# Four weight loads and three weight scalings moved to later places in a two-layer transformer kernel

## The chip, the cores and the metric

The kernel runs on the 8 cores of one Trainium2 chip. Each core works on 4 of 32 sequences and runs the same program; no core waits for another. The metric is the device time in microseconds (us) of the slowest core, as the median of several executions.

The engines of a core, by the names that the profile uses: PE (TensorE, matrix products; PEld is its loading of weights), DVE (VectorE), ACT (ScalarE), POOL (GpSimd) and SP (SyncE, which here issues all DMA transfers). Each engine runs its own instruction list in order. Semaphores join the lists.

## The reference

The input is 32 sequences of 256 tokens with 128 channels, all float32. Two layers are applied, each with attention and a feed-forward part beside each other:

```python
xn = layernorm(x)
x = x + attention0(xn) + ffn0(xn)
xn = layernorm(x)
x = x + attention1(xn) + ffn1(xn)
```

- attention0: 16 heads of 8 channels in a window of 128 tokens, a second attention over 64 pooled "latent" positions, a sigmoid gate that mixes the two, and an output projection.
- ffn0: one 128x128 matrix with ternary weights. Its input is clipped at a bound that depends on the largest normalized value of the *whole* input, over all 32 sequences. So each core reads all of `x`.
- attention1: 16 heads with a hyperbolic distance: scores are minus the squared arccosh of an inner product, with a causal mask.
- ffn1: five ternary matrices with a scale for each output channel:

```python
h = silu(tlin(x, w1_w, w1_s)) * tlin(x, w2_w, w2_s)
h = gelu(tlin(h, h1_w, h1_s))          # 512 x 512
h = gelu(tlin(h, h2_w, h2_s))          # 512 x 512
return tlin(h, w3_w, w3_s)             # tlin: (x @ w.T) * s
```

## The kernel before, in words

The five engine programs are written by hand as lists of calls (`@block.sync`, `@block.vector`, `@block.gpsimd`, `@block.scalar`, `@block.tensor`). The place of a call in its list is the order of execution; no planner stands behind it. The argument `s` is the sequence (0 to 3) of the core, `n` mostly one of six 1024-column units of scores.

**The opening.** All of `x` comes in four chunks of 1 MB (`px`, in the tiles `zc` and `zs`), each treated as two halves. A half is normalized (`half_normed`, 8 tensor_scalar on DVE, line 586, or 8 activations on ACT, line 1438), transposed by PE (`half_t`, line 2077), scaled by ACT (`half_scaled`, line 1453), and DVE takes its largest magnitude (`half_most`, line 591). After all eight, `most_of_all` and `ternary_weights` give the clipping bound. The first steps of sequences 0 and 1 are woven in between.

**Restacking.** The window scores of layer 0 need queries and keys split into three bf16 parts (`split`, on POOL or DVE) and laid out anew. SP writes the parts to DRAM scratch (`write_parts`, lines 415 to 419) and reads them back in another layout (`unstack`, line 439) into `q_st` and `k_st`. `write_parts(0, 0)` waits for `split(0, 0)`, and `unstack` waits for the write. PE then runs `window_scores` (lines 1921, 1928 and 1882 for the mask), DVE takes `window_maxima` (line 679), and from these maxima come a shift, the exponentials on ACT, the masks on POOL (`window`, lines 1247 to 1253) and the attention products on PE (`attend`, lines 1990 and 1993).

**The later weights.** Four loads of SP carry them: `rest_bf` (512 KB), `rest` (641 KB, with `w3t`), and `load_deep(0)` and `load_deep(1)` (`h1t` and `h2t`, 1 MB each). Before their use, three are multiplied by their channel scales, in place, by one tensor_tensor each with both operands in SBUF: `last_weights` (`w3t`, 128x512, DVE line 607), `deep_weights(1)` (`h2t`, 128x2048, DVE line 603) and `deep_weights(0)` (`h1t`, 128x2048, POOL line 1313). Each raises `layer1_set`; PE's first `project1` and `feed1` and DVE's first `clamp_cosh` wait for all four scalings of layer 1.

**The latent part**, on DVE: `pool_tokens` (lines 685, 686), `latent_projections` (695 to 704), `latent_maxima` (722, 723), `latent_sums` (728 to 730), `latent_scaled` (735); on PE `latent_scores` (2065), `latent_weights_t` (2094). PE's list runs, for the stretch after the first attention scores, `attend(0, 0, 0)`, `latent_weights_t(1)`, `attend(0, 0, 1)`, `project_values0(1)` (line 2057), `window_scores(1, 0)`. So the second half of attention of sequence 0 stands behind the latent weights of sequence 1, and the window scores of sequence 1 behind both.

Of the kernel before, what the change touches and what calls it, by code (L numbers as in the profile page):

```python
# [186 lines left out]
def bc(ap, shape):  # L187
    return ap.to_broadcast(list(shape))


def build(nc, A, out):
    ctx = ExitStack()
    with ctx:
# [109 lines left out]
        def use(name, s):  # L303
            b = holder[s, name]
            return Use(b, b.uses.index((s, name)))
# [73 lines left out]
        def _(sp):  # L379
            def load(pack):  # L380
                sp.dma_start(packs[pack][:], A[pack]).then_inc(pack_in[pack], 16)
# [5 lines left out]
            def load_scales():  # L387

                sp.dma_start(zc[:, KEEP:KEEP + 4 * HID], A["scales"]).then_inc(scales_in, 16)

            def load_deep(n):
                w = (h1t, h2t)[n]
                sp.dma_start(w[:], A[("h1t", "h2t")[n]].rearrange("(c p) n -> p c n", p=P)).then_inc(deep_in[n], 16)
# [15 lines left out]
            def write_parts(layer, s):  # L409

                sp.wait_ge(parts_ready[layer][s], 1)

                q, k = (parts[layer][:, side] for side in range(2))
                for part, slots in enumerate((slice(0, 3), slice(3, 6), slice(6, 8))):
                    sp.dma_start(scr[s, layer, 0, :, slots, :], bc(q[:, part:part + 1, :], [P, slots.stop - slots.start, T])).then_inc(scr_written[layer][0].sem, 16)
                to = scr[s, layer, 1]
                sp.dma_start(to[:, 0:6, :].rearrange("p (a b) t -> p a (b t)", a=2),
                             bc(k.rearrange("p b t -> p (b t)").unsqueeze(1), [P, 2, 3 * T])).then_inc(scr_written[layer][1].sem, 16)
                sp.dma_start(to[:, 6:8, :], k[:, 0:2, :]).then_inc(scr_written[layer][1].sem, 16)

            def unstack(layer, s):


                if s:
                    use(f"exp{EXP_ORDER[-1]}" if layer == 0 else f"min{UNITS - 1}", s - 1).wait_full(sp)
                elif layer == 0:
                    sp.wait_ge(k_cleared, 1)
                    sp.wait_ge(q_cleared, 1)
                if layer:
                    for side, stack in enumerate((q_st[1], k_st[1])):  # L430
                        sp.wait_ge(scr_written[1][side].sem, scr_written[1][side].at(s))
                        sp.dma_start(stack[:], scr[s, 1, side].rearrange("(p r) s t -> (r s) p t", p=HP)).then_inc(stacked[1].sem, 16)
                    return
                half = P // 2
                by_head = lambda side: scr[s, 0, side].rearrange("(p e d) s t -> e (d s) p t", e=2, d=HD)
                for side, stack in enumerate((q_st[0], k_st[0])):
                    sp.wait_ge(scr_written[0][side].sem, scr_written[0][side].at(s))
                    for e in range(2):
                        sp.dma_start(stack[e * half:(e + 1) * half, :, e, :], by_head(side)[e]).then_inc(stacked[0].sem, 16)
# [24 lines left out]
            load_chunk(3)  # L464
            load_scales()
            load("near")
            load("rest_bf")
            load("rest")
            load_deep(0)
            load_deep(1)  # L470
            write_parts(0, 0)
            unstack(0, 0)
            write_parts(0, 1)
            stack_maxima(0, 0)
            stack_maxima(0, 1)
# [27 lines left out]
        def _(dve):  # L503
# [23 lines left out]
            def normed(s):  # L527
                dve.wait_ge(rstd0, 1)
                if s > 1:
                    use("xT", s - 2).wait_full(dve)  # L530
                for k in range(BLK):
                    last = V.tensor_scalar(xn[:, s % 2, k, :], x[:, s, k, :], mean_of(st, s)[:, k:k + 1], rs[:, s, k:k + 1], ALU.subtract, ALU.mult)
                last.then_inc(xn_ready[s], 1)
# [55 lines left out]
            def half_most(n):  # L589
                use("z", n).wait_drained(dve)  # L590
                V.tensor_reduce(out=most[:, n:n + 1], in_=by_channel[n % 2], axis=AX_X, op=ALU.max, apply_absolute_value=True).then_inc(most_taken, 1)  # L591
# [6 lines left out]
            def deep_weights(n):  # L598

                dve.wait_ge(deep_in[n], 16)  # L600
                dve.wait_ge(scales_in, 16)
                w, scale = ((h1t, r3), (h2t, r4))[n]
                V.tensor_tensor(w[:], w[:], bc(scale.unsqueeze(1), [P, HC, HID]), ALU.mult).then_inc(layer1_set, 1)

            def last_weights():
                dve.wait_ge(pack_in["rest"], 16)
                V.tensor_tensor(w3t[:], w3t[:], bc(s3.unsqueeze(1), [P, HC, D]), ALU.mult).then_inc(layer1_set, 1)
# [73 lines left out]
            def pool_tokens(s):  # L681
                use("xT", s).wait_drained(dve)
                if s:
                    use("rqkv", s - 1).wait_full(dve)
                own(V.tensor_reduce(out=pooled[:, 0, :], in_=xn_t[s % 2][:].rearrange("p (l c) -> p l c", c=POOL), axis=AX_X, op=ALU.add))
                V.tensor_copy(pooled[:, 1, :], pooled[:, 0, :]).then_inc(pooled_ready.sem, 1)
# [29 lines left out]
            def latent_maxima(s):  # L716
                u = use("lmax", s)
                u.wait_full(dve)
                scores = u.ap.rearrange("p (k h l) -> p k h l", k=BLK, l=NLAT)
                if s:  # L720
                    dve.wait_ge(prob_q_ready.sem, prob_q_ready.at(s - 1))
                own(V.tensor_reduce(out=lmax[:], in_=scores, axis=AX_X, op=ALU.max))
                V.tensor_tensor(lscore[:], scores, bc(lmax[:].unsqueeze(3), [P, BLK, LH, NLAT]), ALU.subtract).then_inc(u.free, 1)
# [26 lines left out]
            def remote_bias(s):  # L750
                u = use("rem", s)
                if s:
                    dve.wait_ge(mixed_ready.sem, mixed_ready.at(s - 1))
                u.wait_full(dve)
                V.tensor_tensor(remote[:], u.ap[:, 0:BLK * (D + H)].rearrange("p (k d) -> p k d", k=BLK), bc(b_rout[:].unsqueeze(1), [P, BLK, D + H]),
                                ALU.add).then_inc(u.free, 1)
# [191 lines left out]
            half_normed(5)  # L948
            layer1_weights()
            normed(3)  # L950
            last_weights()
            pool_tokens(0)
            half_most(2)
            half_most(3)
            latent_projections(0)
            deep_weights(1)
            half_most(4)
            latent_maxima(0)
            pool_tokens(1)
# [15 lines left out]
            latent_projections(1)  # L975
            latent_maxima(1)
            remote_bias(0)
            pool_tokens(2)
            latent_sums(1)
            latent_scaled(1)  # L980
# [189 lines left out]
        def _(pool):  # L1170
# [65 lines left out]
            def clip_input(s):  # L1236
                pool.wait_ge(weights_ready, 1)
                use("xT", s).wait_drained(pool)
                G.tensor_scalar(xa_t[:, s], xa_t[:, s], thr[:], nthr[:], ALU.min, ALU.max).then_inc(xq_ready.sem, 1)

            def window(s, n):

                use(f"exp{n}", s).wait_drained(pool)
                c = prob0[:, n * UNIT:(n + 1) * UNIT]
                if n < 4:
                    t = c.rearrange("p (h q) -> p h q", q=T)
                    G.affine_select(out=t[:, :, 0:P], in_=t[:, :, 0:P], compare_op=ALU.is_gt, fill=0.0, base=0,  # L1247
                                    pattern=[[0, 4], [1, P]], channel_multiplier=-1)
                    G.affine_select(out=t[:, :, P:T], in_=t[:, :, P:T], compare_op=ALU.is_gt, fill=0.0, base=0,
                                    pattern=[[0, 4], [-P, P]], channel_multiplier=P + 1).then_inc(masked0.sem, 1)  # L1250
                else:
                    t = c.rearrange("p (h q) -> p h q", q=P)
                    G.affine_select(out=t, in_=t, compare_op=ALU.is_gt, fill=0.0, base=0,  # L1253
                                    pattern=[[0, 8], [1, P]], channel_multiplier=-1).then_inc(masked0.sem, 1)
# [53 lines left out]
            def deep_weights(n):  # L1308

                pool.wait_ge(deep_in[n], 16)  # L1310
                pool.wait_ge(scales_in, 16)
                w, scale = ((h1t, r3), (h2t, r4))[n]
                G.tensor_tensor(w[:], w[:], bc(scale.unsqueeze(1), [P, HC, HID]), ALU.mult).then_inc(layer1_set, 1)
# [20 lines left out]
            split(0, 0)  # L1334
            chunk_scales(3)
            residual0(1)
            deep_weights(0)
            residual0(2)
            residual0(3)
            split(0, 1)  # L1340
# [6 lines left out]
            window(0, 0)  # L1347
            window(0, 2)
            window(0, 4)
            clip_input(2)  # L1350
            window(0, 3)
            clip_input(3)
# [1138 lines left out]
```

## Time and profile before

| what | value |
|---|---|
| runs of the kernel before | 366.5, 367.8, 370.63 us; median 367.8 |
| profiled execution: span of its slowest core (core 0) | 366.4 us; no time around the span is given for it |
| spans of the eight cores | 357.4 to 366.4 us |
| DVE busy | 265.9 us, 73% of the span |
| PE busy | 259.9 us, 71% |
| ACT busy | 230.3 us, 63% |
| POOL busy | 172.1 us, 47% |
| chain that ended last, by engine | PE 34%, DVE 33%, ACT 13%, issue 10%, DMA 6%, SP 3%, POOL 2% |
| DMA | 28.96 MB, mean 79 GB/s over the span |

A busy share is an average over stages with different limits: no engine is full over the span, and the chain that ended last passes between PE and DVE. So a change in one stage is read from that stage. The granted clock is that of PE: 1.0 in a row is 2.4 GHz and 0.5 is 1.2 GHz.

### The profile page before, as it was taken

To read this page: it belongs to the slowest core of one execution; us is meant where nothing else is said; L and a number is where in the kernel's file an instruction comes from. 1 tells how busy PE (TensorE), PEld (TensorE's weight loads), DVE (VectorE), ACT (ScalarE), POOL (GpSimd) and SP (SyncE) were. 2 spreads that over 40 slices of the span, in tenths; PEclk is the share of its full clock that TensorE was granted. 3 is DMA by queue.
4 is the path that set the end of the run, shared out by engine and by line. 5 is a ranking of instruction groups with operands and counts; after the bars stand their busy time and mean duration, and the time that the engine had idled before them with its cause. 6 is when DMAs were issued, how large, how long until landed. Compare 5 with 4: busy or idle time off the path is not lost.

```text
span 366.4 us, 5886 instructions; the slowest of 8 cores (357.4 to 366.4 us)
## 1 busy us (share of the span) xinstructions
PE 259.9 (71%) x2186; PEld 196.6 (54%) x2186; DVE 265.9 (73%) x486; ACT 230.3 (63%) x319; POOL 172.1 (47%) x184
## 2 busy tenths in 40 slices
PE   0165074597697979799546987969780468999894
PEld 0054062364464758557246854757760347887784
DVE  3799999659966894489997459997888525975210
ACT  3096844171246232669953785993899798999722
POOL 5698530470349132158966045793509244573000
PEclk9999558589968999979956796996998578999999
DMA  6999733026035011404000430700000070000000
GB/s 166 319 323 314 257 76 116 3 63 170 0 118 114 2 55 63 115 5 112 2 1 2 140 91 14 219 15 2 0 2 2 0 219 12 17 0 2 2 14 14
DMA packets 33920, 28.96 MB, mean 79 GB/s; under 512 B 1476, under 2 KB 31588, under 8 KB 33252
## 3 DMA queue, kind: packets, MB, share of 16 engines
q1 hardware_dynamic: 33892, 28.59, 27.0%
q8 instruction: 17, 0.28, 0.3%
q14 instruction: 11, 0.09, 0.1%
HBM read 19.61 MB, written 8.91 MB: 78 GB/s over the span
## 4 chain that ended last, share of the span: by engine, by line
PE 34%; DVE 33%; ACT 13%; issue 10%; DMA 6%; SPq 3%; POOL 2%; DVEq 0%; ACTq 0%; POOLq 0%
PE pu L2163 5%; DMA zc<-in_x_all 4%; DVE nmax L679 4%; PE pav L2163 3%; PE pu L1960 3%; DVE zc L654 3%; DVE zs L591 2%; DVE zc L586 2%; PE pm L2011 2%; DVE zmin L664 2%; ACT zs L1601 2%; ACT zc L1602 2%; PE pu L2155 2%; PE pm L2184 2%; PE pu L2156 2%
## 5 line engine op out<-in xcount | busy, mean ns | idle before, releaser
L1285 POOL TENSOR_TENSOR zs<-zc,zs 128x1024 f32<-128x1024 f32 x19 | 45.0, 2394 | 20.5 <-ACT zc L1602 20.5
L664 DVE TENSOR_REDUCE zmin<-zc 128x4 f32<-128x1024 f32 (+1 forms) x24 | 28.4, 1211 | 0.3
L2163 PE MATMUL pu<-hid,h1t 128*128 128x256 f32 x96 | 25.3, 419 | 3.2 <-DVE zc L654 3.2
L1601 ACT ACTIVATE zs<-zc,below 128x1024 f32<-128x1024 f32 x24 | 27.3, 1137 | 0.1
L1960 PE MATMUL pu<-pack_early,zs 128*128 128x128 f32 x144 | 26.5, 316 | 1.0 <-ACT prob L1643 1.0
L1602 ACT ACTIVATE zc<-zc,above 128x1024 f32<-128x1024 f32 x24 | 27.2, 1133 | 0.0
L1290 POOL TENSOR_TENSOR zs<-zs 128x1024 f32<-128x1024 f32 x9 | 19.1, 2125 | 16.9 <-ACT zs L1626 16.9
L1551 ACT ACTIVATE prob<-pu 128x1024 f32<-128x1024 f32 x16 | 16.0, 1022 | 14.3 <-PE pu L1944 14.3
L1626 ACT ACTIVATE zs<-zs 128x1024 f32<-128x1024 f32 x24 | 24.3, 1043 | 0.1
L2163 PEld LDWEIGHTS pu<-hid,h1t 128*128 128x128 f32 x96 | 19.8, 212 | 6.8 <-issue 3.9
L654 DVE SCALAR_TENSOR_TENSOR zc<-pu,pack_rest 128x1024 f32<-128x1024 f32 x16 | 19.4, 1219 | 5.4 <-PE pu L1904 3.4
L1643 ACT ACTIVATE prob<-pu 128x1024 f32<-128x1024 f32 x18 | 18.4, 1020 | 7.9 <-PE pu L1967 5.5
L2163 PE MATMUL pav<-hid,h2t 128*128 128x256 f32 x96 | 22.5, 382 | 0.0
L1960 PEld LDWEIGHTS pu<-pack_early,zs 128*128 128x128 f32 x144 | 20.2, 166 | 2.7 <-issue 1.9
L1990 PE MATMUL pu<-prob,v_st 128*32 128x256 f32 x224 | 18.7, 400 | 4.0 <-ACTq L1647 3.4
L886 DVE TENSOR_TENSOR zs<-zs 128x1024 f32<-128x1024 f32 x12 | 16.2, 1378 | 5.3 <-ACT zs L1626 5.3
L679 DVE TENSOR_REDUCE nmax<-pu 128x4 f32<-128x768 f32 (+1 forms) x19 | 19.4, 1031 | 0.4 <-DVE hid L901 0.2
L2163 PEld LDWEIGHTS pav<-hid,h2t 128*128 128x128 f32 x96 | 17.5, 190 | 2.5 <-issue 0.4
L2011 PE MATMUL pm<-pack_early,xn 128*128 128x128 f32 x16 | 4.5, 374 | 17.6 <-DVE xf L539 16.8
L1253 POOL TENSOR_SCALAR_AFFINE_SELECT prob<-prob 128x1024 f32<-128x1024 f32 x8 | 9.0, 1124 | 15.6 <-ACT prob L1551 15.6
L2011 PE MATMUL pm<-pack_early,emb 128*128 128x128 f32 x16 | 3.5, 359 | 17.6 <-DVE emb L874 14.5
L1247 POOL TENSOR_SCALAR_AFFINE_SELECT prob<-prob 128x512 f32<-128x512 f32 x16 | 10.6, 664 | 9.6 <-ACT prob L1551 9.4
(316 smaller groups left out, 780.8 us busy)
## 6 DMA issues: line engine op xcount, KB each, us to landing
scr<-parts SPq DMA_DIRECT2D x16, 192.0 KB, 2.6
scr<-parts SPq DMA_DIRECT2D x8, 384.0 KB, 3.0
zc<-in_x_all SPq DMA_DIRECT2D x2, 1024.0 KB, 11.8
zs<-in_x_all SPq DMA_DIRECT2D x2, 1024.0 KB, 14.4
scr<-parts SPq DMA_DIRECT2D x16, 128.0 KB, 2.9
q_st<-scr SPq DMA_DIRECT2D x8, 256.0 KB, 4.2
k_st<-scr SPq DMA_DIRECT2D x8, 256.0 KB, 5.2
q_st<-scr SPq DMA_DIRECT2D x4, 512.0 KB, 4.7
```

What stands on the lines that cost most here:

```text
L654: V.scalar_tensor_tensor(per_head(zc[:, n * UNIT:(n + 1) * UNIT]), per_head(u.ap), -MIN_COSH, bc(floor.unsqueeze(1), [P, heads, width]), A ...
L664: last = V.tensor_reduce(out=zmin[:, h:h + heads], in_=zc[:, n * UNIT:(n + 1) * UNIT].rearrange("p (h k) -> p h k", k=width), axis=AX_X, o ...
L679: V.tensor_reduce(out=dst, in_=src, axis=AX_X, op=ALU.max, negate=True).then_inc(u.free, 1)
L1285: G.tensor_tensor(zs[:, c], zc[:, c], zs[:, c], ALU.add).then_inc(sum_done[n], 1)
L1290: G.tensor_tensor(zs[:, c], zs[:, c], zs[:, c], ALU.mult).then_inc(sq_done[s][n], 1)
L1601: S.activation(low, z, ACT.Sqrt, bias=below[:], scale=0.5)
L1602: return S.activation(high, z, ACT.Sqrt, bias=above[:], scale=0.5)
L1626: S.activation(zs[:, c], zs[:, c], ACT.Ln).then_inc(ln_done.sem, 1)
L1643: S.activation(dst.rearrange("p (s e) c -> p e s c", e=2), u.ap.rearrange("p (e s c) -> p e s c", e=2, c=width), ACT.Exp, scale=-4.0 * SCA ...
L1960: PE.matmul(u.ap[:, o + p * P:o + (p + 1) * P], zs[:, n * UNIT + o + p * P:n * UNIT + o + (p + 1) * P], ident[:], start=(p == 0), stop=Fal ...
L1990: PE.matmul(u.ap[32 * g:32 * g + 32, v * BANK:v * BANK + T], strip(0, h), first(h), start=(e == 0), stop=False)
L2163: last = PE.matmul(u.ap[:, c * T:(c + 1) * T], w[:, k, c * P:(c + 1) * P], src[:, k, :], start=(k == 0), stop=(k == HC - 1))
```

## The change

Three edits of order; no instruction is added or dropped. On SP, `write_parts(0, 0)` and `unstack(0, 0)` go ahead of the four loads of the later weights. On DVE, `last_weights` and `deep_weights(1)` go from the opening to behind `remote_bias(0)`. On POOL, `deep_weights(0)` goes from between two residual additions to behind `window(0, 4)`.

```diff
@@ SP
             load("near")
+            write_parts(0, 0)
+            unstack(0, 0)
             load("rest_bf")
             load("rest")
             load_deep(0)
             load_deep(1)
-            write_parts(0, 0)
-            unstack(0, 0)
             write_parts(0, 1)
@@ DVE
             layer1_weights()
             normed(3)
-            last_weights()
             pool_tokens(0)
             half_most(2)
             half_most(3)
             latent_projections(0)
-            deep_weights(1)
             half_most(4)
             latent_maxima(0)
...
             latent_maxima(1)
             remote_bias(0)
+            last_weights()
+            deep_weights(1)
             pool_tokens(2)
             latent_sums(1)
@@ POOL
             residual0(1)
-            deep_weights(0)
             residual0(2)
...
             window(0, 2)
             window(0, 4)
+            deep_weights(0)
             clip_input(2)
             window(0, 3)
```

## Rows read from the trace of the kernel before

**Rows 1.** Busy us (instructions) by stretch: PE, PEld, DVE, ACT, POOL; clock, DMA share, GB/s.

```profile
37.00:45.10 8.10, 0.00 (x0) 0.00 (x0) 8.10 (x13) 7.10 (x17) 5.10 (x2) 0.57 0.76 254
...
70.30:79.90 9.60, 8.80 (x56) 6.16 (x54) 3.43 (x12) 6.10 (x9) 6.88 (x12) 0.72 0.02 3
79.90:87.20 7.30, 6.24 (x90) 4.00 (x91) 6.43 (x15) 2.72 (x5) 2.63 (x4) 1.00 0.84 191
87.20:97.50 10.30, 8.36 (x98) 5.08 (x97) 9.75 (x20) 2.95 (x8) 3.47 (x4) 1.00 0.21 71
```

**Rows 2.** The chain that ended last: start us, us, what.

```profile
45.69 0.60 DVE pack_rest L607
...
50.62 2.20 DVE h2t L603
...
80.44 5.85 DMA k_st<-scr
```

**Rows 3.** Instructions of line 586: ns min/median/max, first and last start.

```profile
L586 DVE TENSOR_SCALAR zc<-zc,zs x16: 331/336/4549, 32.3 to 43.4; 128x128 f32<-128x128 f32 x16
```

**Rows 4.** Timeline of POOL: start us, us, instruction, [idle before, releaser].

```profile
37.50 4.50 POOL L1313 TENSOR_TENSOR h1t<-h1t,zc 128x2048 f32<-128x2048 f32 x1 [2.36 <-DMA h1t<-in_h1t]
...
79.67 1.10 POOL L1253 TENSOR_SCALAR_AFFINE_SELECT prob<-prob 128x1024 f32<-128x1024 f32 x1
```

**Rows 5.** Timeline of DVE.

```profile
32.32 2.14 DVE L586 TENSOR_SCALAR zc<-zc,zs 128x128 f32<-128x128 f32 x8
...
37.03 6.68 DVE L586 TENSOR_SCALAR zc<-zc,zs 128x128 f32<-128x128 f32 x8
...
49.02 0.56 DVE L695 TENSOR_TENSOR pack_first<-pm,pack_first 32x128 f32<-32x128 f32 x2
...
53.88 0.67 DVE L722 TENSOR_REDUCE lmax<-pm 128x8 f32<-128x512 f32 x1
...
80.23 0.41 DVE L685 TENSOR_REDUCE pooled<-xn_t 128x64 f32<-128x256 f32 x1
...
87.20 1.22 DVE L679 TENSOR_REDUCE nmax<-pav 128x8 f32<-128x1024 f32 x1 [0.67 <-PE pav L1882]
```

**Rows 6.** Timeline of SP: issues of the first scratch write and its last restacking.

```profile
31.38 4.05 SPq L415 DMA_DIRECT2D scr<-parts  x3
...
44.13 1.31 SPq L439 DMA_DIRECT2D k_st<-scr  x2
```

**Rows 7.** Timelines of ACT and PE in the opening.

```profile
37.85 6.25 ACT L1438 ACTIVATE zs<-zs 128x128 f32<-128x128 f32 x16
...
34.51 1.09 PE L2077 MATMUL pu<-pack_early,zc 128*128 128x128 f32 x8 [0.55 <-DVE zc L586]
...
48.02 1.95 PE L2077 MATMUL pu<-pack_early,zc 128*128 128x128 f32 x8
50.63 2.04 PE L2065 MATMUL pm<-pack_first 96*128 96x256 f32 x4 [0.67 <-DVE pack_first L701]
...
55.83 0.40 PE L1921 MATMUL pu<-k_st,q_st 64*128 64x128 bf16 x8
```

**Rows 8.** Instructions of line 891 (DVE), and POOL's timeline beside the first.

```profile
L891 DVE TENSOR_TENSOR zs<-zc,zs x5: 1218/1226/2522, 176.6 to 328.1; 128x1024 f32<-128x1024 f32 x5
...
173.40 4.68 POOL L1285 TENSOR_TENSOR zs<-zc,zs 128x1024 f32<-128x1024 f32 x2
```

**Rows 9.** Timeline of PE round the latent weights of sequence 1.

```profile
82.09 0.40 PE L1993 MATMUL pu<-prob,v_st 128*32 128x128 f32 x8
83.14 0.66 PE L2094 MATMUL pm<-pack_early,prob_q 128*128 128x128 f32 x4 [0.64 <-DVE prob_q L735]
...
85.16 0.81 PE L2057 MATMUL pm<-w_v,xn_t 128*128 128x160 f32 x4
```

**Rows 10.** Stretches of low granted clock, columns as in the first group.

```profile
47.00:55.20 8.20, 7.53 (x33) 6.32 (x34) 8.07 (x13) 4.49 (x6) 2.32 (x3) 0.50 0.25 55
...
99.60:106.40 6.80, 6.00 (x14) 4.32 (x15) 6.23 (x17) 1.12 (x3) 2.42 (x3) 0.50 0.50 156
```

## The prediction, made before the changed kernel was run

> **What bounds the kernel now.** I read the busy time by stretches first. From 37.0 to 45.1 us VectorE (DVE) is busy for 8.10 of 8.10 us and from 79.9 to 87.2 for 6.43 of 7.30; between 70.3 and 79.9 it is busy for only 3.43 of 9.60 [rows 1]. So of the two places that the change touches, both are full on DVE, and the idle stretch lies just ahead of the second. The chain of waits, read next, agrees for the first place: it runs along DVE, through `last_weights` (0.60 us) and `deep_weights(1)` (2.20 us) [rows 2]. Round 80 us the chain leaves DVE for the DMA of the second restacking, 5.85 us [rows 2]. The row to stop at is the list of line 586: a 128x128 tensor_scalar takes 331 to 336 ns, but one took 4549 ns [rows 3]. POOL's `deep_weights(0)` ran from 37.50 for 4.50 us [rows 4], and the half that met it took DVE 6.68 us where the half before took 2.14 [rows 5]. DVE did not work in that time; it stood behind POOL.
>
> **The change, part by part.** All times are of the profiled execution (span 366.4 us), on its own time axis.
>
> *The loads.* SyncE (SP) issues its first scratch write at 31.38, when `split(0, 0)` allows it; the key restacking, which waits for that write, is issued only at 44.13 to 45.4 [rows 6]. Between them the write queues behind the deep weights. With four loads moved behind it, the write finds a nearly empty queue and the stacks come some us sooner. I cost this at nothing, since PE's own order covers it: PE reaches the first window scores after the last two transposed halves, at 55.83 [rows 7], and at 49.5 even when all of the gain below arrives. Bounds: nothing, if the stacks come sooner at all; 1.1 us lost if they don't (44.8 for the last issue plus the 5.85 us that a restacking takes in [rows 2] is 50.6). The loads, 3.2 MB, then start near 40; at the 254 GB/s of this stretch [rows 1] they last until 53, and their first user runs at 74. `write_parts(0, 1)`, next in SP's queue, comes due near 49.5 and may wait for the tail of them; its restacking is issued 20 us later.
>
> *The first place, taken away.* Without POOL's 4.50 us, the half falls from 6.68 to 2.14: 4.54 us [rows 5]. `last_weights` gives 0.60 and `deep_weights(1)` 2.20 [rows 2]. Sum 7.3, all on DVE's path. Not all of it arrives. `latent_projections(0)` moves from 49.02 [rows 5] by 4.54 + 0.60 to 43.9; PE starts the latent scores 1.61 us after it (50.63 against 49.02) and needs 2.04 [rows 7], so they are ready at 47.5, while DVE would be free for them at 46.6. `latent_maxima(0)` goes from 53.88 to 47.5: **6.3 us earlier** and 0.9 lost. What POOL does behind its scaling (two residual additions) moves up with it and releases nothing here. ScalarE does not bind: its two normalized halves end at 44.1 as before [rows 7], and its next copy is needed at 45.5. Bounds: 5.1 (nothing of the 2.20 arrives) to 7.3.
>
> *The second place, added.* DVE's new work stands behind `remote_bias(0)`, ahead of `pool_tokens(2)` at 80.23 [rows 5], that is behind the idle stretch and not in it. POOL's new work stands behind `window(0, 4)`, which ends at 80.77 [rows 4], ahead of `clip_input(2)` and `window(0, 3)`. So the 4.50 us of POOL and the 0.60 + 2.20 us of DVE meet. No row shows these operations together, so I bound them by the nearest ones. A DVE tensor_tensor of two SBUF operands (line 891) takes 1.22 us and once 2.52, the first one at 176.6 [rows 8]. A POOL tensor_tensor was running then and ended at 178.08; DVE ended 1.07 us after it, 0.15 short of its own length. So the two exclude each other. The Trainium skill, "SBUF — State Buffer", section "Who interferes with whom", says that a DVE instruction with two SBUF inputs contends with a GpSimd instruction that reads SBUF, and that whoever issues first keeps the shared port pair for its whole instruction. By that rule alone the moved work would cost 0.5 + 0.6 + 4.5 + 2.2 = 7.8 us, with no overlap at a handover; the rows of line 891, which agree on the rest, show 0.15 us of overlap at one, so they give a little less.
>
> By the rows: `last_weights` waits 0.5 us for `window(0, 4)`, takes 0.6; POOL takes the next 4.5; `deep_weights(1)` 2.2. That is 7.8, less 0.3 for the handovers: 7.5. If DVE gets both its operations in first, `latent_sums(1)`, with two SBUF operands, stands behind POOL instead: within 1 us the same sum. Queued behind on DVE are `pool_tokens(2)`, `latent_sums(1)`, `latent_scaled(1)` and `split(0, 2)`. PE waits for the third: `latent_weights_t(1)` began at 83.14 on release by DVE [rows 9], and then begins at 90.6. Behind it on PE stand the second half of attention, the values and the second window scores. DVE stood 0.67 us ahead of their maxima [rows 5] while the restacking DMA of the chain held PE; I count 0.4 of it as spare, so `window_maxima(1, 0)` moves from 87.20 by **7.1 us**. `window(0, 3)`, late by 7 on POOL, ends at about 89.5, under the same cover. Bounds: 3.0 (no exclusion, below) to 7.8.
>
> *PE's clock.* PE ends the first half of attention at 82.5 [rows 9] and would now stand until 90.6. Before, after PE had stood from 35.6 to 47.0, the granted clock was 0.50 for 8.2 us of work; and from 99.6, after short stands, for 6.8 us [rows 10]. The 0.50 is 1.2 GHz of 2.4. Eight transposes take 1.95 us there and 1.09 at full clock [rows 7], a factor of 1.79. The 2.8 us of f32 work ahead of the window scores, from 83.14 to 85.97 [rows 9], would grow by 2.2 and the scores (0.8) by up to 0.6; part of that lies beside DVE's split and copies. Bounds 0 and 2.8; I take **2.0**, near the upper end, since the nearest row (47.0 to 55.2) is low throughout.
>
> *Sum.* -6.3 + 7.1 + 2.0 = +2.8 us: 369.2 on the span's 366.4. The median of the runs, 367.8, stands 1.4 above that span, so I forecast **370.6 us**. Everything after 90 us hangs on this chain, so I let the difference stand to the end.
>
> **The rivals.**
> 1. *PE stays slow, slower than the forecast by much.* Place: from `window_maxima(1, 0)` over the following 10.3 us, in which PE was busy for 8.36 at full clock [rows 1]. At 1.79 that is 15.0, or 4.7 us more: 375.3. It decides if the clock is still 1.2 GHz when that maximum starts; speaking for it, the chain there does run through PE; against it, the 6.8 us row [rows 10].
> 2. *POOL and DVE run side by side.* Then `window(0, 3)` is 4.5 us later, at 87.0, the second half of attention and the values need 2.3 more, and the window scores start at 89.3, 3.0 late: -3.3, or 364.5. Against it: [rows 3, 8].
> 3. *The added work hides under the restacking DMA* (5.85 us in the chain [rows 2]) and the front's gain stays: -6.3, 361.5. Against it: DVE is 88% busy there [rows 1].
> 4. *The front gives less*, because ACT or the stacks bind at 5.1 or below: 371.8.
> 5. *The change doesn't do what it says*: the loads come too late for the moved scaling. They have about 20 us in hand; each one beyond that adds one, 371.6 for the first.
>
> **How the numbers follow.** This kernel's measurement can tell about 1% from no change: 364.1 to 371.5. Forecast (369.2 to 372.2 with its bounds) 0.50, of which a quarter lies above 371.5; rival 1 0.18; rival 2 0.18, a little under half of it below 364.1; rival 3 0.07; rival 4 0.06; rival 5 0.01. Slower: 0.12 + 0.18 + 0.06 = 0.36. Faster: 0.08 + 0.07 and a rest, 0.16. Same: 0.48. The range reaches over rival 2 and most of rival 1: 364.0 to 374.8.
>
> **What would show it.** Right: line 586 has no instruction above 1.4 us; `window_maxima(0, 0)` starts near 51.8 instead of 58.0; near 74 one of the moved DVE operations, or the one behind them, lasts 4 us longer than its work; PE stands for 8 us ahead of line 2094, with a granted clock of 0.50 after it. Wrong: `deep_weights(0)` beside an unslowed `deep_weights(1)` (rival 2), or a first window maximum later than 53 (rival 4), or DVE idle ahead of its second window maximum by more than 4 us (rival 1).

## The result, and the profile after

The changed kernel took **372.67 us** (median of 371.61, 372.32, 373.02 and 379.15) where the kernel before took 369.07 beside it on the same chip. The ratio is **1.0117**, with a 95% interval of 1.0063 to 1.0171: 4.3 us slower (0.0117 of 369.07), between 2.3 and 6.3. The forecast was 370.6 us in a range of 364.0 to 374.8, so the time lies in the range and the sign is right; in ratios the forecast said 1.008. Of the 2.1 us by which the absolute time lies higher, 1.3 is the kernel before itself (369.07 with one more run, 370.34, against the 367.8 of the three runs that the forecast started from).

Runs in which one die (four of the cores) had a lower clock than the other, as the one of 379.15 us, are left out of all ratios, so the 4.3 us are not the 3.6 between the medians; the profiled executions of e1 and e5b were such runs, and only their rows ahead of 90 us are used.

| profiled execution | before | after |
|---|---|---|
| span of the slowest core | 366.4 us (core 0) | 370.6 us (core 3) |
| DVE busy | 265.9 us | 267.1 us |
| PE busy | 259.9 us | 263.2 us |
| POOL busy | 172.1 us | 174.0 us |

No instruction was added, so the extra busy time is the same work standing or running slower. All rows of after are core 3's unless another is named.

The list of line 586, which answers to [rows 3] (ns min/median/max, first and last start):

```profile
L586 DVE TENSOR_SCALAR zc<-zc,zs x16: 329/336/662, 32.3 to 39.1; 128x128 f32<-128x128 f32 x16
```

The 4549 ns are gone. The one of 662 ns belongs to the earlier half and stands behind POOL's residual additions (line 1227). It is not new: core 0, shown in [rows 3], had none, but four cores before (1, 2, 3 and 7) had one of 658 to 660 ns there, and four after (3, 4, 5 and 7) have one or two of 662 to 672. The timeline of DVE over the opening (start us, us, instruction, [idle before, releaser]), which answers to [rows 5], and one row of POOL's:

```profile
32.26 2.46 DVE L586 TENSOR_SCALAR zc<-zc,zs 128x128 f32<-128x128 f32 x8
...
37.29 2.12 DVE L586 TENSOR_SCALAR zc<-zc,zs 128x128 f32<-128x128 f32 x8
...
41.76 0.40 DVE L686 COPY pooled<-pooled 128x64 f32<-128x64 f32 x1
...
48.04 0.69 DVE L722 TENSOR_REDUCE lmax<-pm 128x8 f32<-128x512 f32 x1 [0.96 <-PE pm L2065]
...
52.23 1.23 DVE L679 TENSOR_REDUCE nmax<-pu 128x8 f32<-128x1024 f32 x1
...
41.48 0.63 POOL L1227 TENSOR_TENSOR x<-x,pack_first 128x256 f32<-128x256 f32 x1 [6.26 <-DVE xn L532]
```

The second half takes 2.12 us instead of 6.68, the first 2.46 instead of 2.14. Line 722 shows the small loss that the prediction counted: DVE stands 0.96 us for PE's latent scores (0.9 foreseen). Another small loss was not foreseen: the copy of `pool_tokens(0)` (line 686) takes 0.40 us, as POOL's last residual addition runs to 42.11. Before it took 0.20 (core 0):

```profile
46.66 0.20 DVE L686 COPY pooled<-pooled 128x64 f32<-128x64 f32 x1
```

At the second place the three engines are read side by side. Timelines of DVE, POOL and PE:

```profile
73.47 0.46 DVE L755 TENSOR_TENSOR remote<-pm,pack_first 128x288 f32<-128x288 f32 x1 [0.91 <-PE pm L2111]
73.85 1.37 DVE L607 TENSOR_TENSOR pack_rest<-pack_rest,zs 128x512 f32<-128x512 f32 x1
75.14 6.60 DVE L603 TENSOR_TENSOR h2t<-h2t,zc 128x2048 f32<-128x2048 f32 x1
...
83.67 0.69 DVE L735 TENSOR_TENSOR prob_q<-prob_q,lrec 128x512 f32<-128x512 f32 x1
...
90.24 1.23 DVE L679 TENSOR_REDUCE nmax<-pav 128x8 f32<-128x1024 f32 x1 [0.27 <-PE pav L1882]
...
73.58 1.09 POOL L1253 TENSOR_SCALAR_AFFINE_SELECT prob<-prob 128x1024 f32<-128x1024 f32 x1
74.64 4.95 POOL L1313 TENSOR_TENSOR h1t<-h1t,zc 128x2048 f32<-128x2048 f32 x1
79.58 2.58 POOL L1239 TENSOR_SCALAR xa_t<-xa_t,thr,nthr 128x256 f32<-128x256 f32 x1
...
75.90 0.43 PE L1993 MATMUL pu<-prob,v_st 128*32 128x128 f32 x8
84.41 1.12 PE L2094 MATMUL pm<-pack_early,prob_q 128*128 128x128 f32 x4 [8.09 <-DVE prob_q L735]
...
88.18 1.26 PE L2057 MATMUL pm<-w_v,xn_t 128*128 128x160 f32 x4
89.38 0.40 PE L1921 MATMUL pav<-k_st,q_st 64*128 64x128 bf16 x8
```

The reader sees a queue of turns. `last_weights` (line 607) stands behind POOL's `window(0, 4)`, which ends at 74.67. `deep_weights(0)` (line 1313) takes 4.95 instead of 4.50 and so stands 0.45 behind line 607. `deep_weights(1)` (line 603) lasts 6.60: POOL ends at 79.59, and DVE ends 2.15 us later, at 81.74, with 2.20 us of work in [rows 2]. PE stands 8.09 us ahead of line 2094 (82.5 to 90.6 was foreseen, 8.1). The busy time by stretches (us; PE, PEld, DVE, ACT, POOL, clock, DMA share, GB/s) then shows the clock:

```profile
68.70:78.90 10.20, 6.63 (x70) 4.94 (x68) 7.90 (x10) 7.31 (x11) 8.84 (x8) 1.00 0.47 104
78.90:89.10 10.20, 4.69 (x39) 3.03 (x40) 8.40 (x13) 0.00 (x0) 4.48 (x4) 0.50 0.18 51
89.10:99.40 10.30, 8.79 (x104) 5.27 (x103) 9.12 (x18) 2.95 (x8) 2.32 (x3) 1.00 0.15 54
```

PE stood for 5.5 us of the middle stretch and worked at 1.2 GHz to its end: line 2094 takes 1.12 us for four instead of 0.66, line 2057 1.26 instead of 0.81 [rows 9]. At 89.10 the clock is back, ahead of the second window maxima at 90.24.

The chain that ended last (start us, us, what) names the path over this place as the prediction had it:

```profile
73.85 1.37 DVE pack_rest L607
75.22 6.52 DVE h2t L603
...
84.41 1.12 PE pm L2094 x4
```

One table puts the terms together. Each event is a start (or an end, where said) in the trace, as the median over the eight cores; "step" is what the shift gains or loses from one event to the next.

| event | before | after | shift | step | foreseen step |
|---|---|---|---|---|---|
| `half_normed(5)` ends (line 586) | 44.32 | 40.12 | -4.20 | -4.20 | -4.54 |
| `latent_maxima(0)` (722) | 54.51 | 48.74 | -5.77 | -1.57 | -1.8 |
| `window_maxima(0, 0)` (679) | 58.66 | 52.89 | -5.77 | 0.00 | 0 |
| `remote_bias(0)` (755) | 79.85 | 73.77 | -6.08 | -0.31 | 0 |
| `latent_scaled(1)` ends (735) | 83.10 | 84.55 | +1.45 | +7.53 | +7.5 |
| `window_maxima(1, 0)` (679, the seventh) | 87.18 | 90.25 | +3.07 | +1.62 | +1.6 (2.0 less 0.4) |

### The profile page after: what moved, and what is told of

Same layout as the page of the kernel before. It is cut to its first block, busy times and chain, and to the rows that moved or that the text cites. A ratio compares the mean times of both kernels' runs of the same rounds, so it can differ in the third digit from the quotient of the medians.

```text
span 370.6 us, 5886 instructions; the slowest of 8 cores (359.3 to 370.6 us)
## 1 busy us (share of the span) xinstructions
PE 263.2 (71%) x2186; PEld 198.9 (54%) x2186; DVE 267.1 (72%) x486; ACT 230.0 (62%) x319; POOL 174.0 (47%) x184
## 4 chain that ended last, share of the span: by engine, by line
PE 35%; DVE 33%; ACT 13%; issue 10%; DMA 5%; SPq 2%; POOL 1%; DVEq 0%; ACTq 0%; POOLq 0%
PE pu L2163 5%; DMA zs<-in_x_all 4%; DVE nmax L679 4%; PE pav L2163 3%; PE pu L1960 3%; DVE zc L654 3%; DVE zs L591 2%; DVE zmin L664 2%; PE pm L2011 2%; ACT zs L1601 2%; PE pm L2184 2%; ACT zc L1602 2%; PE pu L2155 2%; DVE h2t L603 2%; PE pu L2156 2%
## 5 line engine op out<-in xcount | busy, mean ns | idle before, releaser
L1990 PE MATMUL pu<-prob,v_st 128*32 128x256 f32 x224 | 19.6, 418 | 4.1 <-ACTq L1647 3.4
L1463 ACT ACTIVATE xn_t<-pm 128x256 f32<-128x256 f32 x4 | 1.5, 385 | 29.2 <-PE pm L2011 29.2
```

The source lines that it names most:

```text
L1990: PE.matmul(u.ap[32 * g:32 * g + 32, v * BANK:v * BANK + T], strip(0, h), first(h), start=(e == 0), stop=False)
```

## The experiments

The theory: the front gives some 6 us, DVE and POOL exclude each other at the new place (7.5 us), and PE's stand lowers its clock (some 2 us). The rivals: the two do not exclude each other and the loss comes from the later loads, or from DVE's own scalings alone, or the clock costs nothing on the path. The table gives all of it in the terms of the result: time is the ratio less one times the median of the kernel before in the same session (369.07, 368.66 or 368.33 us); the other columns are shifts and steps in us as above, medians over the eight cores.

| kernel | ratio, 95% interval | time, us | shift at line 722 | step, `remote_bias(0)` to `latent_scaled(1)` | step from there to the second window maxima | shift at these |
|---|---|---|---|---|---|---|
| the change | 1.0117 (1.0063 to 1.0171) | +4.3 | -5.77 | +7.53 | +1.62 | +3.07 |
| e4: loads as before | 1.0085 (1.0060 to 1.0110) | +3.1 | -6.22 | +7.64 | +1.82 | +3.75 |
| e6b: PE kept busy | 1.0058 (1.0024 to 1.0092) | +2.1 | -6.60 | +7.58 | +0.77 | +2.10 |
| e7b: DVE's part alone | 1.0076 (1.0044 to 1.0109) | +2.8 | -2.49 | +3.27 | +1.58 | +2.68 |
| e3: DVE's part elsewhere | 1.0001 (0.9968 to 1.0033) | 0.0 | -6.34 | +3.92 | +2.42 | -0.04 |
| e2: POOL's part elsewhere | 0.9944 (0.9925 to 0.9962) | -2.1 | -6.43 | +3.28 | +1.77 | -1.18 |
| e5b: POOL's part alone, elsewhere | 0.9895 (0.9861 to 0.9930) | -3.9 | -5.09 | +0.02 | -0.21 | -5.12 |
| e1: both in idle places | 0.9842 (0.9821 to 0.9863) | -5.8 | -5.93 | +0.54 | +0.27 | -4.79 |
| e8b: as e1, loads as before | 0.9842 (0.9801 to 0.9883) | -5.8 | -6.87 | +0.46 | -0.39 | -6.50 |

The shifts hold the scatter of the opening: in e7b, where nothing ahead of `half_normed(5)` is changed, that event comes 0.93 us earlier than in the profiled execution of before. So differences under 1 us in the two columns of shifts are not read; the two columns of steps are differences inside one trace.

### e1 and e8b: all three scalings in idle places

```diff
@@ POOL (against the changed kernel)
             split(0, 1)
+            deep_weights(0)
...
             window(0, 4)
-            deep_weights(0)
@@ DVE
             normed_again(2)
+            deep_weights(1)
             latent_projections(1)
+            last_weights()
             latent_maxima(1)
             remote_bias(0)
-            last_weights()
-            deep_weights(1)
```

e8b is the same with SP's list as it was in the kernel before (the four loads ahead of `write_parts(0, 0)`).

> The changed kernel, but the three scalings stand where their engines were idle: deep_weights(0) on POOL right behind split(0, 1), deep_weights(1) on DVE right behind normed_again(2), last_weights right behind latent_projections(1). Theory (the moved work costs only where it meets a full DVE queue and the other engine's lock): the 5.8 us won in the opening stay, window_maxima(1, 0) comes 5 to 6 us before the kernel before, and the total is 5 to 6 us faster than before (ratio 0.984 to 0.987). Rival A (the late loads cost the time): the total stays within 1% of the changed kernel, slower than before. Rival B (the opening's gain is lost again later whatever stands in between): within 1% of before.

> As e1_idle_places (all three scalings in idle stretches of POOL and DVE) with SP's old order of loads. Theory (the order of the loads gives at most 1 us either way): 0.981 to 0.987 of before, as e1_idle_places with 0.984. Rival (the later loads are what lets the front start earlier): 0.989 or more.

Both came to 0.9842, 5.8 us faster than before (medians 362.89 and 362.05 us), and so beat both kernels. The second window maxima come 4.79 us earlier in e1, a little under the 5 to 6 expected, and 6.50 in e8b. The timelines of e8b (core 0: DVE, POOL, PE) show the places where the scalings cost next to nothing:

```profile
65.71 2.38 DVE L603 TENSOR_TENSOR h2t<-h2t,zc 128x2048 f32<-128x2048 f32 x1
...
70.58 0.67 DVE L607 TENSOR_TENSOR pack_rest<-pack_rest,zs 128x512 f32<-128x512 f32 x1
71.96 0.69 DVE L722 TENSOR_REDUCE lmax<-pm 128x8 f32<-128x512 f32 x1 [0.71 <-PE pm L2065]
...
51.85 4.52 POOL L1313 TENSOR_TENSOR h1t<-h1t,zc 128x2048 f32<-128x2048 f32 x1
...
78.05 0.66 PE L2094 MATMUL pm<-pack_early,prob_q 128*128 128x128 f32 x4 [0.66 <-DVE prob_q L735]
```

DVE still waits for PE after each of its scalings (0.95 us behind the first, 0.71 behind the second), so both lie in time that DVE had to spare, the idle stretch of [rows 1]. The exclusion is at work here too, but it is POOL that stands: its two operations of line 1219 beside line 603 last 3.12 us in e8b (core 0) and 1.33 in the change. What comes of it on the path is small: `window(0, 4)` is late on POOL, and the copy of `pool_tokens(2)` takes 0.68 us beside it instead of 0.20, most of the step of 0.46. PE stands 0.66 us ahead of line 2094, 0.64 in [rows 9]. The whole gain of the front stays to the end: e1 differs from the change only in where the three scalings stand, and has its later loads, so the second place made the change slower and the later loads did not. The order of the loads gives nothing in either pair (e1 and e8b, the change and e4). It can be seen, though: with the later loads POOL had to wait for one of them in e1 (core 4), off the path.

```profile
54.81 4.50 POOL L1313 TENSOR_TENSOR h1t<-h1t,zc 128x2048 f32<-128x2048 f32 x1 [3.44 <-DMA h1t<-in_h1t]
```

### e2 and e3: one engine's part moved away

e2 takes POOL's edit from e1 and leaves DVE's as in the change; e3 takes DVE's edit from e1 and leaves POOL's as in the change.

> The changed kernel with POOL's deep_weights(0) moved up behind split(0, 1), where POOL idles; DVE's two scalings stay behind remote_bias(0). Theory: deep_weights(1) takes 2.3 us in place of 6.6, PE stands some 3 to 4 us ahead of line 2094 in place of 8.1, the clock falls for a shorter time or not at all, and the total is 2 to 4 us faster than before. Rival A (no exclusion, DVE's queue alone costs the time; or the late loads do): deep_weights(1) as long as in the changed kernel, or the total within 1 us of it.

> The changed kernel with DVE's two scalings moved up into DVE's idle stretch; POOL's deep_weights(0) stays behind window(0, 4). Theory: POOL's 4.5 us hold the next DVE operation that needs the shared side (the copy of pool_tokens(2) or the division bound of latent_sums(1)) for about 4 us, so PE still stands some 5 us ahead of line 2094, and the total lies between 2 us faster than before and the same as before. Rival (no exclusion): those DVE operations keep 0.2 to 0.5 us, latent_weights_t(1) is on time, and only attend(0, 0, 1) waits for window(0, 3): PE stands for 3 to 4 us ahead of line 1990 and not ahead of line 2094; the total 2 to 3 us faster than before.

In e2 (core 3) the timelines of DVE and PE read:

```profile
75.07 1.30 DVE L607 TENSOR_TENSOR pack_rest<-pack_rest,zs 128x512 f32<-128x512 f32 x1
76.30 2.28 DVE L603 TENSOR_TENSOR h2t<-h2t,zc 128x2048 f32<-128x2048 f32 x1
...
81.36 1.12 PE L2094 MATMUL pm<-pack_early,prob_q 128*128 128x128 f32 x4 [3.88 <-DVE prob_q L735]
```

With `deep_weights(0)` gone, the very same `deep_weights(1)` takes 2.28 us instead of 6.60, and the kernel is 2.1 us faster than before, at the lower end of what was expected. In e3 (core 7) the timelines of DVE, POOL and PE show what stands behind POOL when DVE's scalings are elsewhere:

```profile
75.21 3.84 DVE L729 TENSOR_TENSOR lrec<-lrec,pack_first 128x8 f32<-128x8 f32 x1
...
74.51 4.51 POOL L1313 TENSOR_TENSOR h1t<-h1t,zc 128x2048 f32<-128x2048 f32 x1
79.02 0.54 POOL L1239 TENSOR_SCALAR xa_t<-xa_t,thr,nthr 128x256 f32<-128x256 f32 x1
...
80.16 1.11 PE L2094 MATMUL pm<-pack_early,prob_q 128*128 128x128 f32 x4 [3.97 <-DVE prob_q L735]
```

A multiplication of 128x8 numbers, 0.17 us in e2 and e7b, lasts 3.84 and ends 0.03 us after POOL. So the exclusion does not need two long operations, and moving DVE's scalings alone does not get rid of it. The rival without exclusion falls, though PE stands 3.97 us and not the 5 expected. The places add up: moving POOL's part away from the change's place is worth 1.73% with DVE's part there (1.0117 to 0.9944) and 1.59% with it elsewhere (1.0001 to 0.9842); DVE's part 1.16% and 1.02%. In both kernels PE stands nearly 4 us, its clock falls (line 2094 takes 1.11 to 1.12 us in these rows), and the column behind `latent_scaled(1)` stays near 2; in e3 it holds another 0.4 to 0.9 us in which PE waits for POOL's `window(0, 3)`.

### e4: the change without the new order of the loads

```diff
@@ SP (against the changed kernel)
-            write_parts(0, 0)
-            unstack(0, 0)
             load("rest_bf")
             load("rest")
             load_deep(0)
             load_deep(1)
+            write_parts(0, 0)
+            unstack(0, 0)
```

> The changed kernel with SP's order of before: the four loads ahead of the first scratch write. Theory (the stacks were covered by PE's order): the key stack lands near 50, PE's first window scores start within 1 us of the changed kernel, and the total is within 1.5 us of the changed kernel. Rival A (the late loads cost the time): 3 us faster than the changed kernel. Rival C (the early stacks carry the opening's gain): the first window scores 2 us or more later and the total 2 us or more slower than the changed kernel.

1.0085 against 1.0117, with intervals that overlap. SP's timeline of the change says what the new order does:

```profile
30.81 1.48 SPq L415 DMA_DIRECT2D scr<-parts  x3
...
35.58 1.28 SPq L439 DMA_DIRECT2D k_st<-scr  x2
36.91 0.61 SPq L381 DMA_DIRECT2D pack_rest_bf<-in_rest_bf  x1
...
38.50 1.45 SPq L393 DMA_DIRECT2D h2t<-in_h2t  x1
```

The key restacking is issued at 35.58 instead of 44.13 [rows 6], and nothing uses it sooner: PE's first window scores begin at 51.34 in the change and at 51.79 in e4 (core 6), each behind PE's own transposes.

```profile
51.79 0.61 PE L1921 MATMUL pu<-k_st,q_st 64*128 64x128 bf16 x8
```

### e5b and e7b: one part of the change by itself

e5b is the kernel before with `deep_weights(0)` behind `split(0, 1)` and nothing else moved. e7b is the kernel before with `last_weights` and `deep_weights(1)` behind `remote_bias(0)` and nothing else moved.

> The kernel before with POOL's scaling deep_weights(0) alone moved, to the place behind split(0,1); DVE's two scalings stay where they were before. Theory (the 4.5 us stall of line 586 is all that the front can give back, and POOL's scaling costs nothing behind split(0,1)): first window maximum near 53 instead of 58.6, second 4 to 5 earlier, time 0.988 to 0.991 of before. Rival (the gain of the front is made up by DVE's own 2.8 us of scalings as well): without them moved, 0.994 or more.

> The kernel before with DVE's scalings last_weights and deep_weights(1) alone moved behind remote_bias(0); POOL's scaling stays as before, so that line 586 still stands 4.5 us. Theory: the front gains at most 2.8 us, less where the PE's latent scores are late; the back costs 0.5 + 2.3 to 3.4 us of DVE on the path and, if PE's clock falls, up to 2 more: 0.5 to 2.5 us slower than before, 1.001 to 1.007. Rival (DVE's part alone makes the change's loss): 1.010 or more, as the change.

e5b, a single moved line, is 3.9 us faster, as expected, and its rival (0.994 or more) lies above the interval. Its list of line 586, and in the second fence its timelines of POOL and DVE (core 5):

```profile
L586 DVE TENSOR_SCALAR zc<-zc,zs x16: 333/339/342, 32.4 to 39.0; 128x128 f32<-128x128 f32 x16
```

```profile
51.36 4.50 POOL L1313 TENSOR_TENSOR h1t<-h1t,zc 128x2048 f32<-128x2048 f32 x1
...
51.37 2.33 DVE L591 TENSOR_REDUCE zs<-hid 128x1 f32<-128x1024 f32 x2
53.62 1.21 DVE L679 TENSOR_REDUCE nmax<-pu 128x8 f32<-128x1024 f32 x1
54.76 1.21 DVE L679 TENSOR_REDUCE nmax<-pav 128x8 f32<-128x1024 f32 x1
```

Here is why this place is free: DVE does reductions while POOL scales, and they run at their own length (line 679 takes 1.22 in [rows 5]). The Trainium skill, "SBUF — State Buffer", section "Who interferes with whom", says that tensor_reduce never contends with GpSimd on this chip; these rows agree, at 1.21 us beside a POOL instruction of 4.50.

In e7b (core 6) the list of line 586, and in the second fence the timelines of DVE and PE:

```profile
L586 DVE TENSOR_SCALAR zc<-zc,zs x16: 331/334/4559, 30.5 to 42.5; 128x128 f32<-128x128 f32 x16
```

```profile
77.96 1.07 DVE L607 TENSOR_TENSOR pack_rest<-pack_rest,zs 128x512 f32<-128x512 f32 x1
78.95 2.28 DVE L603 TENSOR_TENSOR h2t<-h2t,zc 128x2048 f32<-128x2048 f32 x1
...
84.02 1.12 PE L2094 MATMUL pm<-pack_early,prob_q 128*128 128x128 f32 x4 [3.79 <-DVE prob_q L735]
```

Without `deep_weights(0)` behind it, line 607 stands only for `window(0, 4)`, and line 603 not at all. DVE's part alone is 2.8 us slower than before (1.6 to 4.0), a little over the 0.5 to 2.5 that was expected: the front gives back 1.56 of its 2.80 us (from `half_normed(5)` to line 722), and the second place takes 3.27, of which 2.80 is the work and the rest the wait for `window(0, 4)`, and 1.58 more behind PE's stand. It is a loss by itself. That it makes the change's whole loss, the rival, does not follow from the ratio, whose interval reaches over 1.010, but falls by e2: there it stands beside a front without the stall, and the kernel is faster than before.

### e6b: PE kept busy while it would stand

```diff
@@ PE (against the changed kernel)
+            def filler(n):
+                spare = use("av0", 0).ap[:, BANK + T:BANK + T + P]
+                for _ in range(n):
+                    PE.transpose(spare, ident[:], ident[:])
...
             attend(0, 0, 0)
+            filler(56)
             latent_weights_t(1)
```

> The change with 56 filler transposes on PE (results unread) while it would stand before line 2094's latent weights. Theory (some 2 us of the change's loss are the second window scores at the low clock): clock stays at 1.0, 1.5 to 2 us faster than the change, 1.003 to 1.008 of before. Rival (the clock costs nothing on the path, the whole loss is the exclusion of DVE and POOL): as the change, 1.010 to 1.013.

1.0058, 2.2 us under the change, though the two intervals overlap. The cores differ, and that gives a comparison inside one execution. Timeline of PE, and in the second fence busy time by stretches, core 5 (line 2099 is the line 2094 of the other kernels):

```profile
74.49 6.33 PE L2002 MATMUL pu<-pack_early 128*128 128x128 f32 x56
82.69 0.65 PE L2099 MATMUL pm<-pack_early,prob_q 128*128 128x128 f32 x4 [1.87 <-DVE prob_q L735]
...
85.46 0.40 PE L1921 MATMUL pav<-k_st,q_st 64*128 64x128 bf16 x8
```

```profile
82.70:86.30 3.60, 3.56 (x53) 2.31 (x54) 3.32 (x7) 0.00 (x0) 0.00 (x0) 1.00 0.28 78
```

The same two views of core 0:

```profile
83.33 0.66 PE L2099 MATMUL pm<-pack_early,prob_q 128*128 128x128 f32 x4 [1.85 <-DVE prob_q L735]
...
87.57 0.51 PE L1921 MATMUL pav<-k_st,q_st 64*128 64x128 bf16 x8
```

```profile
84.40:87.80 3.40, 3.40 (x38) 2.26 (x32) 2.15 (x5) 0.00 (x0) 0.00 (x0) 0.50 0.53 152
```

With the clock at 1.00 the second window scores follow line 2099 by 2.77 us; with 0.50 for 3.4 us in between by 4.24; in the change by 4.97. The clock was expected to stay at 1.0, but only cores 5 and 7 kept it, so the filler removed part of the term. From the end of `latent_scaled(1)` to the second window maxima these two cores take 3.69 us, the other six 5.20 to 5.32, and the change 5.70 (median). The clock's price on this path is thus 2.0 us (5.70 less 3.69), and the rival that it costs nothing falls.

The kernels of e5b, e6b, e7b and e8b had run once before on a chip on which the kernel before itself took 375.17 us (as e5, e6, e7 and e8). They lay the same way: the fastest runs were 364.26 us for POOL's part alone, 369.66 with PE kept busy, 360.12 for the idle places with the old loads (ratio 0.9648, 0.9560 to 0.9737), and DVE's part alone had a ratio of 1.0125 (1.0052 to 1.0199). Tenths of a per cent can't be read from them.

## Why the prediction was right, and where it was off

- **The front, -6.3: right, 0.2 too large.** The table has 5.8, but the opening scatters by up to 1 us between executions. Counted inside each trace, from the start of the earlier half of line 586 to `latent_maxima(0)`, on the cores on which no residual addition meets that half (0, 4, 5 and 6 before; 0, 1, 2 and 6 after), it takes 21.54 us before and 15.47 after. Of these 6.07 us, 4.52 lie ahead of the end of `half_normed(5)`, with 4.54 foreseen, and 1.55 behind it, with 1.8 foreseen. Of the missing 0.25, 0.20 is the copy of line 686, on all eight cores. Before, `last_weights` had its turn ahead of POOL's last residual addition (1.02 us there); with it gone, the addition goes ahead of the copy. The prediction said of two residual additions that they release nothing; that an addition can also hold DVE up was not in its sum.
- **The loads at nothing: right.** Two pairs of kernels that differ in them alone agree within their intervals.
- **The second place, +7.5: right, by the turns that were named, though 7.53 is in part luck.** The forecast of the step came off the row of line 891 [rows 8]. Inside the traces `pool_tokens(2)` starts 8.04 us behind `remote_bias(0)` instead of 0.38 (medians), so the turns cost 7.66. Behind that 0.23 came back, which was not foreseen: `window(0, 3)` of POOL no longer runs there, and line 735 takes 0.69 us instead of 0.84. By the rule of the Trainium skill alone ("SBUF — State Buffer", "Who interferes with whom") it was 7.8; the rows agree with it but for the handovers, where each operation ends 0.05 to 0.15 us sooner than its own length behind the other (line 603 2.15 us behind POOL, line 1313 4.37 behind line 607). The 0.4 us counted as spare are there too: DVE's idle time ahead of the second window maximum fell from 0.67 to 0.27.
- **The clock, +2.0: right.** Together with the spare time 1.62 was measured against 1.6, and the cores of e6b that kept the clock give 2.0 for the clock alone. Rival 1 falls, as the clock is 1.00 again at 89.1, ahead of 90.24; rival 2 by e2 and e3; rival 3 as the work stands on the chain; rival 4 as the first window maximum came 5.8 earlier; rival 5 as POOL did not wait for its load at the new place.
- **The whole.** On these steps +3.1 at the second window maxima against +2.8 foreseen. The time came out at +4.3 (2.3 to 6.3). At the first window maxima of sequences 2 and 3 the shift is 3.66 and 3.25 us, so the assumption that the difference stands to the end is borne out that far. At the last instruction of line 891, near 325 us, it is 5.03. But between the first and the last of line 891 the shift of e2 goes from -1.43 to -2.44 and that of e8b from -6.87 to -5.25, with code that is the same as before there, so what comes behind is not clear of scatter and stays open. The forecast was 0.8% slower, the likeliest outcome under 1%, and the measured 1.2% is just above, with an interval on both sides of 1%. Of the 1.5 us between +2.8 and +4.3, 0.2 is the front, which was taken as too good; the rest is not settled.

## What to carry to other kernels

Before a POOL operation is moved, look at what DVE runs beside it at the new place: beside reductions 4.50 us of POOL cost nothing (e5b), beside tensor_tensor from SBUF nearly all of it lands on DVE, even on an instruction of 0.17 us (e3), and so it did on the tensor_scalar of line 586 in the kernel before. "Later" is not "idle": from line 722 to the second window maxima the change loses 8.8 us at its new places, and e1 and e8b lose 1.1 and 0.4 with the same three scalings, DVE's two just ahead of waits that DVE has anyway. And a wait put ahead of PE is paid twice, once as time and once as the lower clock of the work behind it (1.6 to 1.8 us in e2, e7b and the change, after what was spare).

## What the runs showed of the hardware

The exclusion goes by turns, both ways. When POOL's 4.95 us ended, the waiting DVE instruction came next, though POOL's own next instruction was ready: line 1239 lasted 2.58 us in the change, and 0.54 in e3, where what DVE had waiting was over 0.03 us after POOL. POOL's next call is thus late by DVE's turn too, which the prediction had not counted; here it lay under the wait of PE. What a DVE instruction stands does not follow its own size in these rows: 2.20 us of work stood 4.40 in the change, and 0.17 us stood 3.67 in e3. And it is not only tensor_tensor that stands: the copy of line 686 took 0.40 instead of 0.20 us beside a residual addition, and the tensor_scalar of line 586 had its 4549 ns [rows 3], while reductions kept their length (e5b).
